# Attention kernel: four score banks, sets of four units, three banks shared by pieces and transposes

## The diff under test

- A slot holds a "set": four units in stages 1, 3, 4, 5 and 6, two in stages 0 and 2. The score banks become four, the av bank one (`pO`), and `pT` goes: transposes and pieces share three `pG` banks in turn, work n waiting for the read-out of work n-3.
- In the small stages the score matmuls of four units are issued side by side (four strips of 32 rows), and so are the av matmuls (four strips of 32 columns). In the large stages they still go by two.
- The transposes of a set are spread over the pieces of the next slot (`between`); the pieces of each slot (`fill`, `tail`) are dealt out anew for the longer slots.
- Keys of stage 6: VectorE copies the whole value into SBUF and the bank is free; GpSimd then makes the masked part and the difference in SBUF.
- The feed-forward's gelu outputs go to eight places in `hid_lo` instead of two buffers `G`. Probabilities and transposed probabilities get new places.

```diff
+        self.GS = 2 if st.self_ and not st.small else 4
+        self.NS = self.NU // self.GS
...
+    def units(self, i):
+        return range(self.GS * i, self.GS * (i + 1))
+    def beside(self, i):
+        us = self.units(i)
+        return [us[c:c + self.HPT] for c in range(0, self.GS, self.HPT)]
+    def tiles(self, us):
+        return sorted({t for u in us for t, _ in self.heads(u)})
...
+def probs_place(U):
+    s = UNITS[U][0]
+    if s == 6:
+        return "KF", U % 8 * SP, SP
+    if s == 5 and U % 8 > 3:
+        return "lo", U % 8 * CHUNK, CHUNK
+    if STAGES[s].self_:
+        return "P", U % 4 * CHUNK, CHUNK
+    return "P", U % 6 * SP, SP
+def turned_place(U):
+    s = UNITS[U][0]
+    if s == 6:
+        return "QF", U % 4 * CHUNK, 3 * T
+    if s == 5:
+        return "hi", (4 + U % 4) * CHUNK, CHUNK
+    if STAGES[s].self_:
+        return "PT", U % 2 * CHUNK, CHUNK
+    return "PT", U % 4 * 3 * T, 3 * T
...
+def between(work, turned, first):
+    out = []
+    at = [first + n * (len(work) - first) // len(turned) for n in range(len(turned))]
+    for i in range(len(work) + 1):
+        out += [e for e, a in zip(turned, at) if a == i]
+        out += work[i:i + 1]
+    return out
...
-    duos = [Ev("duo", s, b, i) for s in range(7) for b in range(B) for i in range(SHAPES[s].ND)]
+    sets = [Ev("set", s, b, i) for s in range(7) for b in range(B) for i in range(SHAPES[s].NS)]
     order = [Ev("lnt", 0, 0), Ev("lnt", 0, 1)] + [Ev("qk", 0, 0, t) for t in range(4)]
-    waiting_av, waiting_trans = [], []
-    for n, d in enumerate(duos):
+    scored, held = [], []
+    for n, d in enumerate(sets):
         order.append(d)
-        if waiting_av and len(waiting_av) >= AV_LAG[waiting_av[0].s]:
-            e = waiting_av.pop(0)
-            order.append(Ev("av", e.s, e.b, e.i))
+        if len(held) > 1:
+            order.append(held.pop(0))
         if n == 0:
             order += [Ev("qk", 0, 0, t) for t in range(4, 8)] + [Ev("v", 0, 0, 0), Ev("v", 0, 0, 1)]
-        pieces = fill(d.s, d.b, d.i)
-        cut = (len(pieces) * CUT) // 2
-        order += pieces[:cut]
-        ready = waiting_trans[:1] if waiting_trans and len(waiting_trans) >= T_LAG[waiting_trans[0].s] else []
-        order += [Ev("trans", e.s, e.b, 2 * e.i) for e in ready]
-        order += pieces[cut:]
-        order += [Ev("trans", e.s, e.b, 2 * e.i + 1) for e in ready]
-        waiting_trans = waiting_trans[len(ready):] + [d]
-        waiting_av.append(d)
-        if d.s in FFS and d.b == B - 1 and d.i == SHAPES[d.s].ND - 1:
-            order += tail(d.s, waiting_av, waiting_trans)
-            waiting_av, waiting_trans = [], []
+        order += between(fill(d.s, d.b, d.i), scored, 0) if scored else fill(d.s, d.b, d.i)
+        scored = [Ev("trans", d.s, d.b, u) for u in SHAPES[d.s].units(d.i)]
+        held.append(Ev("av", d.s, d.b, d.i))
+        if d.s in FFS and d.b == B - 1 and d.i == SHAPES[d.s].NS - 1:
+            order += tail(d.s, held, scored)
+            scored, held = [], []
...
-        pS = [bank("pS0"), bank("pS1")]
-        pT = [bank("pT0"), bank("pT1")]
-        pO = [bank("pO0"), bank("pO1")]
-        pG = [bank("pG0"), bank("pG1")]
+        pS = [bank("pS%d" % i) for i in range(4)]
+        pO = bank("pO")
+        pG = [bank("pG%d" % i) for i in range(3)]
...
+            def work_start(e):
+                n = work_no[e] - 3
                 if n > 0:
-                    f = piece_at[n]
-                    if f.kind == "q" and f.s == 6:
+                    f = work_at[n]
+                    if f.kind == "trans":
+                        wait(pe, pt_ready, unit(f) + 1)
...
-                elif e.kind == "duo":
-                    for t in sh.tiles(e.i):
-                        if st.self_:
-                            wait(pe, k_ready, k_no[Ev("qk", s, b // 2, t)])
-                        else:
-                            if st.small:
-                                wait(pe, ql_ready, ql_no[Ev("ql", s, b // 2, t)])
-                            else:
-                                wait(pe, q_ready, q_no[Ev("q", s, b // 2, t)])
-                            wait(pe, k_ready, k_no[Ev("k", s, b, t)])
-
-                    U = unit(e, 2 * e.i)
-                    if U > BASE[5]:
-                        wait(pe, maxed, U)
-                    else:
-                        wait(pe, exped, U)
+                elif e.kind == "set":
                     qc = slice(b % 2 * T, (b % 2 + 1) * T)
                     kc = qc if st.self_ else slice(0, SP)
                     n = T if st.self_ else SP
                     rows = 128 // sh.HPT
-                    for i in range(sh.G if s < 6 else 0):
-                        for u in range(2):
-                            t, r = sh.heads(2 * e.i + u)[i]
-                            rg = slice(rows * r, rows * (r + 1))
-                            ins = mm(pS[u][0:T, i * T:i * T + n], QF[rg, q_tile(s, b, t), qc], KF[rg, k_tile(s, b, t), kc],
-                                     True, True)
-                    for p in range(2 if s == 6 else 0):
-                        for u in range(2):
-                            t, r = sh.heads(2 * e.i + u)[0]
-                            rg = slice(rows * r, rows * (r + 1))
-                            ins = mm(pS[u][0:T, 0:SP], query_parts(b, t)[p][rg], hid_hi_t[rg, k_tile(s, b, t), 0:SP],
-                                     p == 0, p == 1)
-                    ins.then_inc(scored, 2)
+                    for us in sh.beside(e.i):
...
+                        bank_read(pe, unit(e, us[-1]) - 4)
+                        for i in range(sh.G if s < 6 else 0):
+                            for u in us:
+                                t, r = sh.heads(u)[i]
+                                rg = slice(rows * r, rows * (r + 1))
+                                ins = mm(pS[u % 4][0:T, i * T:i * T + n], QF[rg, q_tile(s, b, t), qc], KF[rg, k_tile(s, b, t), kc],
+                                         True, True)
+                        for p in range(2 if s == 6 else 0):
+                            for u in us:
+                                t, r = sh.heads(u)[0]
+                                rg = slice(rows * r, rows * (r + 1))
+                                ins = mm(pS[u % 4][0:T, 0:SP], query_parts(b, t)[p][rg], hid_hi_t[rg, k_tile(s, b, t), 0:SP],
+                                         p == 0, p == 1)
+                        ins.then_inc(scored, len(us))
...
-                    wait(pe, pt_ready, U - 1)
                     for i in range(sh.G * sh.KT):
                         lhsT = probs(U)[0][:, i * sh.krows:(i + 1) * sh.krows]
-                        ins = nc.tensor.transpose(pT[U % 2][0:sh.krows, i * T:(i + 1) * T], lhsT, ident[0:T, 0:T])
+                        ins = nc.tensor.transpose(g[0:sh.krows, i * T:(i + 1) * T], lhsT, ident[0:T, 0:T])
...
-                    pe.wait_ge(pt_ready, unit(e, 2 * e.i + 1) + 1)
-                    ob, emptied = attention_out(e)
                     o = e.i // sh.per
                     if e.i % sh.per == 0:
-                        wait(pe, ao_lo, emptied)
+                        n = aos.index(Ev("ao", s, b, o))
+                        if n:
+                            wait(pe, ao_lo, ao_no[aos[n - 1]])
                         for m in range(sh.KT):
                             wait(pe, v_ready, v_no[Ev("v", s, b, o, m)])
-                    for i in range(sh.G):
-                        for m in range(sh.KT):
-                            vs, vc = v_place(Ev("v", s, b, 0, m))
-                            for u in range(2):
-                                t, r = sh.heads(2 * e.i + u)[i]
-                                h = t * sh.HPT + r
-                                ins = mm(ob[sh.M * r:sh.M * (r + 1), (t % 4) * T:(t % 4 + 1) * T],
-                                         V[0:sh.krows, vs, vc + h * sh.M:vc + (h + 1) * sh.M],
-                                         turned(unit(e, 2 * e.i + u))[0][0:sh.krows, (i + m) * T:(i + m + 1) * T], m == 0, m == sh.KT - 1)
+                    for us in sh.beside(e.i):
+                        wait(pe, pt_ready, unit(e, us[-1]) + 1)
+                        for i in range(sh.G):
+                            for m in range(sh.KT):
+                                vs, vc = v_place(Ev("v", s, b, 0, m))
+                                for u in us:
+                                    t, r = sh.heads(u)[i]
+                                    h = t * sh.HPT + r
+                                    ins = mm(pO[sh.M * r:sh.M * (r + 1), (t % 4) * T:(t % 4 + 1) * T],
+                                             V[0:sh.krows, vs, vc + h * sh.M:vc + (h + 1) * sh.M],
+                                             turned(unit(e, u))[0][0:sh.krows, (i + m) * T:(i + m + 1) * T], m == 0, m == sh.KT - 1)
                     ins.then_inc(attended, 1)
...
```

(199 more changed lines are left out.)

172 lines of the change are left out of this document (80 added, 92 removed).

## The program it belongs to

```python
# every attention stage; B=8, N=112, S=112 (self) or 375 (context), 16 heads
q = (x @ wq).reshape(B, S, HEADS, D_HEAD).transpose(0, 2, 1, 3)
k = (ctx @ wk).reshape(B, T, HEADS, D_HEAD).transpose(0, 2, 1, 3)
v = (ctx @ wv).reshape(B, T, HEADS, D_HEAD).transpose(0, 2, 1, 3)
attn = jnp.einsum('bhid,bhjd->bhij', q, k) * SCALE
attn = jax.nn.softmax(attn, axis=-1)
out = jnp.einsum('bhij,bhjd->bhid', attn, v)
out = out.transpose(0, 2, 1, 3).reshape(B, S, INNER)
return out @ wo + bo
...
# after stages 1 and 3 (stage 6: without the value half)
h = x @ Wp + bp
a, gate = jnp.split(h, 2, axis=-1)
return a * jax.nn.gelu(gate, approximate=False) @ Wf + bf
```

## The kernel as it stood

| | us |
|---|---|
| median of 3 runs (lowest to highest) | 1829.3 (1829.3 to 1832.1) |
| the profiled execution's own time | 1827.6 |
| its span in the profile | 1825.6 |
| TensorE busy | 1720.5 (94%) |
| TensorE weight load busy | 1423.7 (78%) |
| ScalarE busy | 1128.0 (62%) |
| VectorE busy | 1037.9 (57%) |
| GpSimd busy | 572.9 (31%) |
| TensorE's share of the chain that ended last | 79% |

### One profiled run, no edit

One profiled execution on the slowest core, in us unless ns is written; L12 is line 12 of the kernel. 1 busy time (PEld: TensorE's weight loads), 2 busy tenths in 40 slices (PEclk: granted clock), 3 DMA queues, 4 the chain that ended last, 5 costly groups with the idle time before them and its releaser, 6 DMA issues.

```text
span 1825.6 us, 38117 instructions
## 1 busy us (share of the span) xinstructions
PE 1720.5 (94%) x13752; PEld 1423.7 (78%) x13752; DVE 1037.9 (57%) x2792; ACT 1128.0 (62%) x3246; POOL 572.9 (31%) x1153
## 2 busy tenths in 40 slices
PE   5799999999989999999999889999999898999978
PEld 5688888787778888887787687878787786777767
DVE  6656544445556656544545556544445777666643
ACT  4656655566735557655656735555566776777791
POOL 2644222222112334222222111222223445455520
PEclk9999999999999999999999999999999999999998
DMA  4421100001111101100001101100011100001000
GB/s 139 153 82 48 62 14 14 14 27 37 46 41 33 41 2 64 45 14 14 27 14 50 42 31 54 44 15 14 14 37 40 50 3 15 18 29 30 1 1 21
DMA packets 37369, 65.66 MB, mean 36 GB/s; under 512 B 6272, under 2 KB 11360, under 8 KB 37184
## 3 DMA queue, kind: packets, MB, share of 16 engines
q1 hardware_dynamic: 37184, 63.22, 10.9%
HBM read 57.67 MB, written 5.54 MB: 35 GB/s over the span
## 4 chain that ended last, share of the span: by engine, by line
PE 79%; DVE 8%; ACT 7%; issue 3%; DMA 1%; POOL 1%; SPq 0%; DVEq 0%; POOLq 0%; ACTq 0%
PE pG L864 48%; PE pS L864 11%; PE pO L864 11%; PE pT L983 9%; ACT P L1090 2%; ACT L1131 1%; DVE full L1273 1%; DVE P L1219 1%; ACT hT_hi L1118 1%; ACT L1090 1%; PE pG L1016 1%; ACT PT L1100 1%; DVE nmax L1209 1%; DVE nmax L1221 1%; ACT G L1131 1%
## 5 line engine op out<-in xcount | busy, mean ns | idle before, releaser
L1328 POOL TENSOR_SCALAR P<-P,rinv 112x112 f32<-112x112 f32 (+1 forms) x768 | 377.1, 502 | 856.0 <-DVE rinv L1234 854.1
L1090 ACT ACTIVATE P<-pS,nmax 112x375 f32<-112x375 f32 (+1 forms) x640 | 305.9, 492 | 167.9 <-DVE nmax L1209 167.8
L1209 DVE TENSOR_REDUCE nmax<-pS 112x1 f32<-112x375 f32 (+1 forms) x448 | 230.6, 552 | 258.2 <-PE pS L864 258.1
L864 PE MATMUL pG<-hT_hi,W 128*128 128x224 f32 (+1 forms) x1408 | 336.3, 315 | 29.9 <-DVE hT_lo L1278 12.7
L1100 ACT ACTIVATE PT<-pT 125x336 f32<-125x336 f32 (+1 forms) x480 | 225.0, 470 | 165.0 <-PE pT L983 164.4
L864 PEld LDWEIGHTS pG<-hT_hi,W 128*128 128x128 f32 x1408 | 248.8, 199 | 48.9 <-DVE full L1273 21.5
L864 PE MATMUL pG<-src,W 128*128 128x376 f32 x1120 | 251.1, 354 | 0.3 <-DVE full L1273 0.3
L983 PE MATMUL pT<-ident,P 112*125 112x112 f32 (+1 forms) x1536 | 238.5, 267 | 2.1 <-POOL P L1328 2.0
L864 PEld LDWEIGHTS pO<-PT,V 125*64 125x64 f32 (+2 forms) x3072 | 149.0, 135 | 116.2 <-ACT PT L1100 108.0
L864 PE MATMUL pS<-KF,QF 64*112 64x376 f32 (+2 forms) x1536 | 223.1, 399 | 14.8 <-ACT P L1090 10.4
L864 PE MATMUL pG<-W,src 128*125 128x512 f32 x840 | 232.6, 407 | 3.0 <-DVE hid_lo_t L1189 1.9
(11 more groups left out here) (81 smaller groups left out, 2489.5 us busy)
## 6 DMA issues: line engine op xcount, KB each, us to landing
wraw<-wts SPq DMA_DIRECT2D x120, 256.0 KB, 2.5
src<-ctx_split SPq DMA_DIRECT2D x64, 282.0 KB, 3.0
ctx_split<-hid_lo_t SPq DMA_DIRECT2D x8, 564.0 KB, 3.7
V<-ctxT SPq DMA_DIRECT2D x8, 376.0 KB, 4.2
V<-wts SPq DMA_DIRECT2D x8, 256.0 KB, 3.1
bo_b<-bo SPq DMA_DIRECT2D x10, 112.0 KB, 2.7
out<-x SPq DMA_DIRECT2D x8, 112.0 KB, 1.9
x<-x_in SPq DMA_DIRECT2D x1, 672.0 KB, 7.1
```

The source lines that it names most:

```text
L864: return nc.tensor.matmul(o, l, r, start=first, stop=last)
L1090: ins = act.activation(o, sc, ACT.Exp, bias=nmax[:, r, i:i + 1], scale=-1.0 if s == 6 else 1.0, accum_out=rsum[:, r, i:i + 1])
L1209: dve.tensor_reduce(nmax[:, r, 0:sh.G], ps, AX.X, ALU.max, negate=True).then_inc(maxed, 1)
L1328: ins = pool.tensor_scalar(o, o, rinv[:, r, i:i + 1], st.nscale, ALU.mult, ALU.mult)
```

## A guess before measuring

The prediction took TensorE to bound the kernel nearly everywhere. From 1829 us it subtracted 36 for four strips and 5 for score waits and added 8 for bank waits: 1796 us, between 1774 and 1824 us 8 times in 10.

## Timing with the edit

Faster: a run takes 3.0% less time than it did.

The changed kernel takes 1773.8 us (median of 4 runs, 1772.7 to 1777.4) beside 1829.5 us before on the same chip: 0.9696 of the time, 95% interval 0.9679 to 0.9713. That is 55.6 us less; 33 had been forecast.

The account below looks back on a forecast made before the run.

Parts of the forecast that it names:

- The large stages keep their matmuls two by two, so the change can save little there: Large context stages: TensorE, busy in 200.0 of 200 us, was expected to save little; no gain was counted.
- Four strips in the small stages, 36 us: Stages 5 and 6: four strips taking the time of two would save 54 us; two thirds counted, 36 us.
- 109 us of scores and av: TensorE time of scores and av in small stages: 33 and 45 us in stage 6, 31 us in stage 5.
- Bank waits, 8 us against: Shared banks fall from four to three and one av bank must be emptied before the next av: 8 us lost.
- Fewer score waits, 5 us: Four score banks remove about half of the 9.0 us in which TensorE waits for maxima: 5 us saved.
- The way to the other side: Stages 0 to 4: transposes stall TensorE 3%, about 40 us; small stages return only 20; about 1849 us; slower 0.14.

## Afterwards

### Why the prediction was right and wrong

The main cause of the 55.6 us is that in the three large context stages scores and av come in half as many groups, each twice as long, so that TensorE passes half as often from one of these kinds of matmul to another. These stages became 56 us shorter (some 2 us of it is work of stage 4 that now falls into stage 5). Going back to sets of two units there, with the new banks kept, cost 46.8 us; splitting only each slot's scores and av into two halves, with every bank, buffer and piece kept, cost 26.5 us.

**"The large stages keep their matmuls two by two, so the change can save little there": wrong, and it is the step that failed.** It read TensorE's 200.0 busy us in 200 as work that must be done, but that busy time holds the losses at the ends of each group of like matmuls too. Two units' scores and av took 1.55 us from start to start; four, in one group of each kind, take 2.75 instead of 3.10 us. That is 0.35 us in each of 32 slots of three stages, 34 us by the trace; the run that split just these groups gave back 26.5 (the three stages alone became 29 us longer). The starts of single matmuls in stage 3 show the loss itself: the last step of a group is 0.10 us longer than its inner steps (scores 0.41 against 0.31 us, av 0.19 against 0.09). The other 20 us of the 46.8 no run took apart. The trace gives an estimate for a part: the last matmul (512 columns) of a piece takes 0.33 us before scores and 0.23 before transposes, so that each of the 96 slots that sets of two add costs some 0.10 us more where its scores begin, 9 us; with the 34 us that is 43 of the 46.8. In the kernel before this entry was dearer: its scores followed transposes of probabilities, which took 0.16 us longer before scores than before a piece (0.41 against 0.25 us). The Trainium skill, TensorEngine Tiling (Array Packing), section "Tiling Modes", says that a change of tiling mode drains TensorE. The trace agrees with it: scores go by strips of 64 rows, av by strips of 64 columns, pieces and transposes by the whole array, and from transposes to a piece the loss is missing. No run separates a drain from whatever else happens at such a handover.

**Four strips in the small stages, 36 us: right in size, partly by luck.** The forecast took half of 109 us of scores and av as saved and counted two thirds of that, because twice as many matmuls are issued in a group and ScalarE comes close to its bound. (The 109 us hold a slip of 1 us: in stage 5 the av of two units hold TensorE for 0.89 us, not 0.96.) Splitting scores and av of these stages into pairs again, with an av between the pairs of scores, cost 34.7 us. Half of the work did nearly go, and about two thirds of it reached the time, but not for those reasons: groups of four units took what groups of two had taken, and ScalarE was busy in 197.5 of 283.1 us of stage 6, the same 70% as before (198.2 of 284.3). The last third went into idle time of TensorE, which waits there for shared banks and for other engines' results. With only the issue order put back to pairs, and the pairs still adjacent, 3.1 us came back, because adjacent score pairs overlapped by themselves and most of the longer av filled idle time.

**Bank waits, 8 us against: much too small.** With scores and av split into pairs again, the small stages of the changed kernel took 434.7 us, against 398.3 before the change: its other parts cost these two stages 36 us. Of these TensorE is busy in 20 (382.0 against 361.6 us), at a lower granted clock (0.85 and 0.92 against 0.94 and 0.97 in stages 5 and 6) and with the 2 us from stage 4, and idle in 16. One cause is shown. Layer-norm transposes now share three banks with the attention's transposes and hold one until VectorE, through its queue, has read it; TensorE waited 20.6 us for this in the small stages, 0.2 us before the change. Letting ScalarE alone empty the bank, which also took some work from VectorE, made the kernel 17.5 us faster, 11.5 of them in the small stages; idle time there fell by 7.7 us only, since part of the wait moved to other read-outs. The Trainium skill, TensorEngine Tiling (Array Packing), section "Performance Considerations", says that tiling speeds up TensorE but not the emptying of PSUM, and that after a fourfold speed-up the PSUM copy may become the bottleneck. Here the groups became twice as fast, and the freed bank agrees in kind, for a read-out that is a layer norm's and not that of the tiled matmuls. The rest, more than 20 us, is open: waits for the normalised input of a layer norm (16.2 us, 2.1 before) and for GpSimd's probabilities (8.4 us, 2.2 before), and the lower granted clock, stand in the trace, but no run took them away singly. For the emptying of the single av bank, the other reason behind the 8 us, no wait of TensorE shows.

**Fewer score waits, 5 us: the waits went, their price is not shown.** In stage 6 the 9.0 us of waits for maxima, half of which the forecast took as saved, became 0.8 us, and 2.9 us came in stage 5; no run priced them alone.

**The way to the other side, stalls of 3% in the large stages because transposes wait in the three shared banks, did not come:** idle time in stages 1, 3 and 4 fell by about 7 us, from 30.4 to 23.0. (Stages 0 to 4 last 1400 us, not the roughly 1300 of the forecast, which changes its 40 us little.)

So the forecast put a net 33 us of gain into the small stages, where 1.5 came, and none into the large context stages, where 56 came. The two errors partly cancelled, and the time ended just below the range.

### What to carry to other kernels

A TensorE that is busy all the time can still be given time back: compare the step from group to group with the steps inside a group, and count the changes between differently tiled groups; issuing more units of one kind in a row makes them fewer, if banks allow it. When buffers are pooled to pay for that, look at the slowest reader of the pool, since every user now waits for it. An undo experiment must be looked at in the trace before its time is believed: putting back an issue order did not put back the serial execution.

### What was not expected of the hardware

- Matmuls on different strips overlap if they stand next to each other, in whatever order: eight score matmuls on four strips took 0.54 us issued by pairs and 0.53 us issued by fours. For av, issue by pairs did cost: 0.93 against 0.72 us for 24 matmuls.
- The lower clock level came after short waits. In the windows view of stage 6 of the changed kernel TensorE was busy for 1.13 us of 2.5, and in the 4.3 us after that the granted clock was 0.60 of full speed, most of it at the lower of the two levels (1.2 and 2.4 GHz):

```profile
1579.00:1581.50 2.50, 1.13 (x5) 0.81 (x5) 2.47 (x9) 2.50 (x9) 0.67 (x2) 1.00 0.00 0
1581.50:1585.80 4.30, 4.20 (x17) 3.69 (x17) 1.60 (x7) 2.21 (x7) 3.53 (x6) 0.60 0.00 0
```

A matmul of 224 columns took 0.41 us there and 0.27 us otherwise. So an idle stretch can cost more than its own length. Where a bank was freed earlier and TensorE idled 7.7 us less in the small stages, the granted clock rose from 0.89 to 0.91 and from 0.92 to 0.94; what the clock alone costs these stages was not measured.
